# Seam between a filter stage and an inverse transform: last rows in transfers of 32, second pair's early half behind the last stores

**Profiler page.** How to read it: one execution, slowest core, us unless ns; L and a number is a source line. 1 busy time by engine, 2 the same in 40 slices (tenths; PEclk the granted TensorE clock), 3 DMA queues, 4 the chain that set the end, 5 groups by cost and what they waited for, 6 DMA issues and landing times.

```text
span 1780.3 us, 76273 instructions
## 1 busy us (share of the span) xinstructions
PE 1674.0 (94%) x32219; PEld 1344.1 (75%) x32219; DVE 1322.1 (74%) x3860; ACT 1216.8 (68%) x2691; POOL 744.8 (42%) x980
## 2 busy tenths in 40 slices
PE   5899999999999989897899999999999999999897
PEld 3566676666676766697788888888888888888574
DVE  2677788888876766687577777777777777775786
ACT  5788887887877755454767777777777767774242
POOL 6554455655554544121224443334454334531011
PEclk8899999999999998998999999999999999999998
DMA  4422333333332322377614333343333343235774
GB/s 118 120 82 76 102 88 83 89 104 98 87 101 77 93 72 57 100 220 236 216 39 88 73 74 70 69 83 85 74 76 67 65 90 83 65 87 130 177 164 73
DMA packets 279286, 175.93 MB, mean 99 GB/s; under 512 B 92045, under 2 KB 272467, under 8 KB 277349
## 3 DMA queue, kind: packets, MB, share of 16 engines
q1 hardware_dynamic: 263890, 151.03, 30.5%
q0 software_dynamic: 12672, 19.63, 7.8%
q10 hardware_dynamic: 2384, 0.40, 0.1%
HBM read 100.43 MB, written 83.46 MB: 103 GB/s over the span
## 4 chain that ended last, share of the span: by engine, by line
PE 70%; DVE 12%; issue 5%; ACT 4%; POOL 4%; DMA 3%; SPq 1%; DVEq 0%; POOLq 0%; ACTq 0%
PE banks L1402 21%; PE banks L1380 11%; PE banks L1383 9%; PE banks L409 6%; DVE zone L611 4%; PE banks L403 3%; PE banks L1697 2%; PE banks L368 2%; PE banks L1684 2%; PE banks L358 2%; PE banks L416 2%; PE banks L382 2%; PE banks L456 1%; DVE st L598 1%; DVE W L653 1%
## 5 line engine op out<-in xcount | busy, mean ns | idle before, releaser
L1442 DVE COPY Gm<-banks 128x448 f32<-128x448 f32 x896 | 549.5, 638 | 181.2 <-PE banks L1380 108.1
L1421 ACT ACTIVATE Gm<-banks 128x448 f32<-128x448 f32 x896 | 515.8, 625 | 211.2 <-PE banks L1380 153.1
L1402 PE MATMUL banks<-Gm,U 128*32 128x128 f32 x12544 | 514.3, 274 | 7.4 <-POOL U L1497 5.3
L1402 PEld LDWEIGHTS banks<-Gm,U 128*32 128x32 f32 x12544 | 337.5, 110 | 50.1 <-issue 44.9
L1383 PE MATMUL banks<-V,zone 118*32 118x224 bf16 x7040 | 292.8, 259 | 3.2 <-issue 3.2
L873 POOL TENSOR_TENSOR W<-W,mx 128x280 f32<-128x280 f32 x196 | 130.6, 666 | 227.1 <-DVE mx L660 225.8
L1514 POOL DMA_DIRECT2D Yd<-Zd x106 | 82.1, 774 | 335.8 <-DMA Yd<-Zd 284.4
L1380 PE MATMUL banks<-V,zone 118*128 118x224 bf16 x1824 | 215.5, 261 | 0.5 <-ACT qT L1207 0.5
L1383 PEld LDWEIGHTS banks<-V,zone 118*32 118x32 bf16 x7040 | 193.5, 96 | 4.3 <-issue 3.3
L1380 PEld LDWEIGHTS banks<-V,zone 118*128 118x128 bf16 x1824 | 156.1, 98 | 48.1 <-issue 38.9
L523 ACT ACTIVATE W<-W,mx 128x140 f32<-128x140 f32 x392 | 156.2, 402 | 0.3
(11 more groups left out here) (191 smaller groups left out, 2616.2 us busy)
## 6 DMA issues: line engine op xcount, KB each, us to landing
W<-Vd SPq DMA_DIRECT2D x392, 49.0 KB
Yd<-YS SPq DMA_DIRECT2D x28, 448.0 KB, 4.9
Zd<-YS SPq DMA_DIRECT2D x56, 224.0 KB, 3.4
UL<-Ud SPq DMA_DIRECT2D x27, 448.0 KB, 4.5
Yd<-Zd POOLq DMA_DIRECT2D x95, 112.0 KB, 3.2
YL<-Yd SPq DMA_DIRECT2D x40, 196.0 KB
zone<-Mbf SPq DMA_DIRECT2D x28, 256.0 KB
Vd<-W SPq DMA_DIRECT2D x56, 112.0 KB
```

What stands on the lines that cost most here:

```text
L1402: ins = e.matmul(p[32 * x:32 * x + 32, :], self.U7[(2 * P + ch) % 3][:, sl, 8 * (3 - q):8 * (3 - q) + 32], self.Gm[:, par, r:r + 2, :], st ...
L1421: e.activation(dst, src, ACT.Copy).then_inc(S["gm_act"], 1)
L1442: v.tensor_copy(dst, src).then_inc(S["gm_dve"], 1)
```

**Timings so far.**

- time, median of 3: 1782.7 us (1779.66 to 1782.99)
- the profiled execution: time, span: 1781.64 us, 1780.3 us
- TensorE busy (matmul): 1674.0 us, 94%
- VectorE busy: 1322.1 us, 74%
- ScalarE, GpSimd busy: 1216.8 us, 744.8 us
- mean granted TensorE clock: 0.975
- TensorE busy from 1640 to 1660 us of the span: 13.29 of 20.00 us
- from 1660 to 1685 us: 23.82 of 25.00 us
- from 1685 to 1710, 1710 to 1735, 1735 to 1760 us: 25.00 of 25.00 us in each

**Computes.**

```python
def _stu_conv(phi, u, n):
    Vf = jnp.fft.rfft(phi, n=n, axis=0)
    Uf_p = jnp.fft.rfft(u, n=n, axis=1)
    Uf_m = jnp.fft.rfft(u * sgn3, n=n, axis=1)
    U_plus = jnp.fft.irfft(Vf[None, :, :, None] * Uf_p[:, :, None, :], n=n, axis=1)[:, :sl]
    U_minus = jnp.fft.irfft(Vf[None, :, :, None] * Uf_m[:, :, None, :], n=n, axis=1)[:, :sl]
    ...
out = jnp.einsum('btkd,k,kde->bte', U_plus, s, Mpp)
out = out + jnp.einsum('btkd,k,kde->bte', U_minus, s, Mpm)
...
t = t + _L1_attn_ref(_ln_t(t), ...)
t = t + _L1_ffn_ref(_ln_t(t), ...)
```

**Modification.** The rows of blocks 6 and 7 that come late are 66 to 97 (32 rows) instead of 64 to 97 (34 rows); rows 64 and 65 now come with the early part (66 rows instead of 64), which the accumulating DMAs of the last pair but one now cover (up to slot 720 instead of 716, in 4 pieces instead of 8). GpSimd zeroes rows 64 and 65 of `ZL`, so VectorE's addition still runs over 34 partitions. The last accumulating DMAs take 512 rows each instead of 544. The early half of pair 1 (four loads) is issued behind the last stores instead of ahead of them, and the stores of the last chunk but one no longer wait for each other.

```diff
@@ add_up
         if c == NCH - 1:
+            q.wait_ge(S["sums"], 28 * Filters.STAGES)
+            for i in range(3):
+                self.pool_steps.tick(q.memset(D["ZL"][i][64:LATE, :], 0.0))
             for i, count in ((0, 128), (1, 96), (2, 96)):
                 q.wait_ge(S[f"d_late{i}"], count)
-        pieces = 2 if c == NCH - 1 else PIECES
+        pieces = PIECES[P]
         rows = 16 * (hi - lo) // pieces
         for i in range(pieces):
             if P or i:
-                q.wait_ge(S["d_ya"], 16 * (PIECES * P + i))
+                q.wait_ge(S["d_ya"], added(P) + 16 * i)
@@ Filters.sync
                 e.dma_start(to, self.YS[0:128:2]).then_inc(S["d_y"], 16)
                 for k in range(2):
-                    if c < NCH - 1:
+                    if c < NCH - 2:
                         e.wait_ge(S["d_y"], stored(c) + 16 + 16 * k)
@@
                     for a in range(4, 8):
-                        load_y(e, D, D["YL0"], a, 0, 0, 0, (G, G, 64, 64)[a - 4]).then_inc(S["d_late0"], 16)
+                        load_y(e, D, D["YL0"], a, 0, 0, 0, (G, G, LATE, LATE)[a - 4]).then_inc(S["d_late0"], 16)
                     e.wait_ge(S["sums"], 28 * (Filters.STAGES - 1))
-                    load_half(e, D, S, 1, 0)
                     for a in range(4, 6):
                         load_y(e, D, D["YL1"], a, 0, 1).then_inc(S["d_late1"], 16)
+        load_half(e, D, S, 1, 0)
         e.wait_ge(S["d_late0"], 64)
         e.wait_ge(S["d_y"], stored(NCH))
         e.wait_ge(S["d_late1"], 32)
         for a in range(6, 8):
-            load_y(e, D, D["YL0"], a, 0, 0, 64, G).then_inc(S["d_late0"], 16)
+            load_y(e, D, D["YL0"], a, 0, 0, LATE, G).then_inc(S["d_late0"], 16)
             load_rest(e, D, 0, a).then_inc(S["d_late0"], 16)
@@
-PIECES = 8
-ADDED = [56 * P for P in range(NCH // 2 - 1)] + [716, SLOTS]
+PIECES = [8] * (NCH // 2 - 2) + [4, 2]
+ADDED = [56 * P for P in range(NCH // 2 - 1)] + [720, SLOTS]
+LATE = 66
@@
 def added(P):
-    return 16 * PIECES * P
+    return 16 * sum(PIECES[:P])
@@ load_rest
-    src = D["Zd"]...[first + 2 * 64:first + 2 * 97 + 1:2, ...]
-    return e.dma_start(D["ZL"][n][64:G, ...
+    src = D["Zd"]...[first + 2 * LATE:first + 2 * 97 + 1:2, ...]
+    return e.dma_start(D["ZL"][n][LATE:G, ...
@@ Inverse.butterfly
             yl = self.YL[n][1][64:G, 1024:2048]
+            v.wait_ge(self.cleared.sem, self.cleared.n)
             ch.tick(v.tensor_tensor(yl, yl, self.ZL[n][64:G, :], ALU.add))
```

More of the change, by code:

```diff
@@ L1606, in load_rest @@
     first = 392 + 196 + a % 2
-    src = D["Zd"].rearrange("(s p b) h x -> s b p (h x)", p=4, b=NB)[first + 2 * 64:first + 2 * 97 + 1:2, n // 2, 2 * (n % 2):2 * (n % 2) + 2]
-    return e.dma_start(D["ZL"][n][64:G, 512 * (a - 6):512 * (a - 6) + 512].rearrange("s (p x) -> s p x", p=2), src)
+    src = D["Zd"].rearrange("(s p b) h x -> s b p (h x)", p=4, b=NB)[first + 2 * LATE:first + 2 * 97 + 1:2, n // 2, 2 * (n % 2):2 * (n % 2) + 2]
+    return e.dma_start(D["ZL"][n][LATE:G, 512 * (a - 6):512 * (a - 6) + 512].rearrange("s (p x) -> s p x", p=2), src)
 def out_rows(A, n, k):
@@ L1637, in __init__ @@
     def __init__(self, nc, ctx, D, S, chains):
-        self.D, self.S, self.steps = D, S, chains["dve"]
+        self.D, self.S, self.steps, self.cleared = D, S, chains["dve"], chains["pool"]
         sb = lambda name, shape, dt=F32: ctx.enter_context(nc.sbuf_tensor(name, shape, dt))
```

**After the run.** About level: a run takes 0.29% less time than it did.

The kernel with the change takes 1778.31 us (median of 21 runs, 1772.87 to 1785.27) beside 1783.18 us for the kernel before (21 runs, 1778.78 to 1788.73). The ratio is 0.9971, 95% interval 0.9961 to 0.9981, so about 5.2 us less (3.4 to 7.0). The profiled execution took 1775.76 us, with a span of 1774.4 us and a mean granted TensorE clock of 0.978. The ratio is taken over all executions and is not the quotient of the two medians.

The account below looks back on a forecast made before the run. The prediction took the inverse's first steps to be bound by a chain through the transfers. Gains of 3.4 + 1.2 = 4.6 us, less 0.3 us, gave 1778.4 us (1782.7 - 4.3), range 1774.8 to 1782.2.

Parts of the forecast that it names:

- The mechanism: At the inverse's first steps, 32-row transfers land sooner, shortening TensorE's waits of 1.4, 5.3 and 1.2 us; at most 7.9 us.
- the row count of the late transfers: Late loads: 32 rows should land much sooner than 34, with 16 engines instead of 2; a 34-row load took 8.50 us.
- The path through VectorE: Pair 1's addition follows pair 0's at once, without 2.49 us idle; combining, then TensorE, starts some 3.4 us earlier.
- the load of 8.50 us: Inverse's first steps: the last 34-row load, 68 KB, takes 8.50 us; VectorE starts pair 1's addition 2.49 us late for it.
- Pair 3's late half: Last accumulating DMAs and pair 3's late half come earlier, taking away TensorE's wait of 1.2 us.
- The term that was too small: TensorE's gain at the inverse's first steps: 3.4 us through VectorE plus 1.2 us for pair 3, 4.6 us together.
- The term that was not there: Pair 1's early half, issued behind the last stores, lands at 1641 to 1643 us; 0.3 us taken off.
- The feared case: Pair 1's early loads land only at 1649 us, TensorE stands 7 us more, 3.4 us return: 1786.5 us; chance of slower 0.08.

**Why the prediction was right, and where its terms were off.**

The forecast was 1778.4 us (4.3 us less), and 1778.31 us was measured, 4.9 us under the kernel before by the medians and 5.2 us by the ratio (0.9971, interval 0.9961 to 0.9981). The mechanism was as forecast. That the number is within 0.1 us is luck: the gain was put 0.6 to 0.9 us too low, and the time before, a median of 3 runs, was 0.5 us lower than that of 21.

- **Main cause: the row count of the late transfers.** The forecast expected loads of 32 rows to land much sooner than those of 34. The last rows of the sums went from 34 to 32 rows in each of eight loads (six from `Zd`, two from `Yd`), and with that from a trickle to a rate over 200 GB/s. The seam, here the stretch from the start of the inverse to the even blocks of pair 3, took 51.71 us before and 46.17 us with the change. With 34 rows put back and all else kept it took 51.66 us, with 33 rows 46.17 us, with 31 rows 65.4 us, though there the early part, in 67 rows, was slow too. The times of these three kernels were 1784.44, 1780.74 and 1798.72 us, beside 1786.29 us of the kernel before in the same series. The case against 34 rows rests on the seam: by its times alone that kernel (0.9982 of the kernel before, 0.9967 to 0.9996) is not clear of the changed one. So neither bytes nor rows set the time, but how far the count can be shared out over the engines: in a stretch with hardly any traffic but the late rows, 34 rows ran at 35 to 56 GB/s with a DMA busy share of 0.14, and 31 rows at a flat 23 GB/s with a share of 0.07. The Trainium skill ("DMA: Bandwidth & Descriptors", the section on why a DMA increments its semaphore by 16) says that a transfer gets the largest number of engines up to 16 that divides its slowest dimensions: 2 for 34 rows, 11 for 33, 16 for 32, 1 for 31. The traces agree with it: the two rates and the two shares stand as about 2 to 1, and 33 rows were as good as 32.
- **The path through VectorE, as forecast.** The forecast said that VectorE's addition for pair 1 (2.49 us idle before) would follow pair 0's at once, and that all behind it would move up by 3.4 us. It did: from the start of the inverse the addition stood at 21.4 us before (1652.75 less 1631.37) and at 18.1 us after, 3.3 us less. TensorE's wait behind the combining fell from 5.27 to 2.81 us, the one ahead of it from 1.44 to 0.58 us. One reading of the forecast was off without harm: the load of 8.50 us, called the last of its kind, is that of pair 1 (issued at 1644.23 us); the two of pair 2 were issued at 1651.50 us.
- **Pair 3's late half, as forecast.** The last accumulating DMAs wait for all late rows, and they started 7.5 us earlier (1661.67 to 1654.20 us). 5.2 us of that is the issue of pair 2's late rows (1651.50 to 1646.31 us), which stand in SyncE's order behind the slow ones; from that issue on it took 10.2 us before and 7.9 us after. VectorE's wait for pair 3 fell from 4.9 to 2.0 us, and TensorE's wait of 1.2 us behind it is gone.
- **The term that was too small.** The forecast's sum, 3.4 us through VectorE and 1.2 us for pair 3, was 4.6 us; at the seam it became 5.5 us. The four parts on TensorE are 0.86 us (1.44 to 0.58), 2.46 us (5.27 to 2.81), 0.88 us (the next group of 16 matmuls took 5.35 instead of 6.23 us) and 1.2 us, 5.4 us together. The three that are waits give 4.5 us, close to the 4.6 us forecast. The third was left out of the forecast, and it is the clock. The 16 matmuls follow each other without idle time in both kernels, but behind TensorE's longer pause the granted clock stayed longer at the lower of its two levels, 1.2 GHz (0.50) instead of 2.4 GHz (1.00): to 1664.5 us, 5.2 us into the group, before, and to 1659.7 us, 3.5 us into it, after. As a mean it was 0.61 over 6.8 us before and 0.71 over 5.9 us after. Time times clock is the same, 4.15 and 4.19 us, so the clock makes up the whole difference; VectorE's wait of 0.6 us for pair 2's late rows, which is gone after the change, held none of these matmuls up. The busy time by stretch shows it (us, then busy time and instructions of TensorE, its weight loads, VectorE, ScalarE and GpSimd, the granted clock, DMA share, GB/s), before:

```profile
1659.20:1666.00 6.80, 6.72 (x18) 4.58 (x19) 6.14 (x10) 0.91 (x2) 0.91 (x1) 0.61 0.50 95
1657.70:1664.40 6.70, 5.12 (x12) 3.58 (x13) 6.04 (x11) 0.91 (x2) 0.91 (x1) 0.50 0.43 105
1664.50:1674.00 9.50, 9.50 (x42) 6.61 (x41) 9.37 (x14) 3.30 (x8) 0.89 (x1) 1.00 0.63 103
```

  and after:

```profile
1656.10:1662.00 5.90, 5.87 (x18) 4.00 (x19) 5.87 (x10) 0.91 (x2) 0.82 (x1) 0.71 0.64 90
1656.30:1659.60 3.30, 3.30 (x9) 2.20 (x9) 3.30 (x6) 0.91 (x2) 0.00 (x0) 0.50 0.76 139
1659.70:1669.70 10.00, 10.00 (x45) 7.11 (x44) 9.87 (x16) 2.87 (x7) 0.82 (x1) 1.00 0.60 122
```

- **The term that was not there.** 0.3 us were taken off for pair 1's early half, loaded behind the last stores. It cost nothing: TensorE went over to it with no wait. Nor did the move bring anything: with the early half back ahead of the stores the kernel took 1780.69 us, a ratio of 0.9967 to the kernel before, and the seam was the same to 0.01 us. The feared case, in which these loads land at 1649 us and cost 7 us, was off by far (its sum, 1782.7 + 7 - 3.4, is 1786.3 us and not 1786.5).
- **Open.** The kernel with 34 rows is 0.18% under the kernel before (0.04% to 0.33%), while its seam is as long as before. Its trace shows no cause. Behind the seam it took 96.5 us, the kernel before 97.2 us, but the kernels with the short seam took 96.7 and 97.2 us there. Profiles of single executions differ by up to 7 us in when the filter stages end (1631 to 1638 us), and whether the fewer accumulating DMAs or the stores without waits help there by 1 or 2 us was not tried.

**What to carry to other kernels.**

Where a small transfer is on the path, look at its number of rows before its bytes: late rows in loads of 32 and 33 were fast here, in loads of 34 and 31 slow, as the Trainium skill's rule of the largest divisor up to 16 ("DMA: Bandwidth & Descriptors", the section on why a DMA increments its semaphore by 16) has it. Give one or two rows to a neighbour transfer to reach a good count, and look what that does to the neighbour's own (67 rows, too, were slow). A low GB/s plateau with a DMA busy share of one tenth or less, while several loads are outstanding, is the sign of it in a profile. Moving the issues around didn't mend it here: with 34 rows the first late load was issued 1.8 us sooner behind the start of the inverse than before, and the seam stayed at 51.7 us. When a pause of TensorE is shortened, count the clock too: here 2.5 us less of waiting gave back another 0.9 us in the matmuls behind it.

**What the runs showed of the hardware.**

- Two rows of small transfers can be worth 18 us in a kernel of 1780: with the late rows in loads of 31 (62 KB, and 67 rows in the early part) it took 1798.72 us, in loads of 33 (66 KB, and 65 rows) 1780.74 us, in the same series. Loads of 31 rows kept the traffic at a flat 23 GB/s, those of 34 rows at 35 to 56 GB/s, while the late stretch ran at a mean of 247 GB/s with 32 rows (1638 to 1649 us) and with 33 (1641 to 1655 us).
- Slow transfers hold up the queue that issues them. The six issues of the `ZL` loads of 34 rows took 362 to 1541 ns each on SyncE in the kernel before, those of 32 rows 394 to 427 ns and those of 33 rows 357 to 383 ns; with 31 rows one took 2997 ns. So even loads of 98 rows behind them were issued later: the next eight took 6.50 us to issue before, 4.66 us after and 3.60 us with 33 rows.
- The granted clock was at its lower level from 1657.7 to 1664.5 us, in the last part of TensorE's wait of 5.27 us and behind it, and for 3.4 us behind the wait of 2.81 us; 16 matmuls in a row took 6.23 us behind the first and 5.35 us behind the second.
